# Hyena and adapter kernel: the preparation stage rearranged

**Profile.** One profiled execution on the slowest core, in us unless ns is written; L12 is line 12 of the kernel. 1 busy time (PEld: TensorE's weight loads), 2 busy tenths in 40 slices (PEclk: granted clock), 3 DMA queues, 4 the chain that ended last, 5 costly groups with the idle time before them and its releaser, 6 DMA issues.

```text
span 2404.1 us, 39766 instructions
## 1 busy us (share of the span) xinstructions
PE 2314.3 (96%) x12804; PEld 1601.3 (67%) x12804; DVE 1547.2 (64%) x2187; ACT 843.4 (35%) x1151; POOL 946.2 (39%) x1190
## 2 busy tenths in 40 slices
PE   6679999999999999999999979999999999999998
PEld 2257777777777777644444426777777777777776
DVE  5834444443444344377777757888888888888886
ACT  3334444444444444344444432222222222222222
POOL 2322222222222222200000026777777777777774
PEclk9879999999999999999999989999999999999999
DMA  6634555445554555589999997855666665665663
GB/s 186 218 101 141 181 174 179 147 156 187 175 168 140 170 168 202 230 316 361 358 358 355 359 360 217 252 176 176 179 177 176 176 177 175 177 180 176 178 179 101
DMA packets 180517, 496.60 MB, mean 207 GB/s; under 512 B 19419, under 2 KB 19740, under 8 KB 159332
## 3 DMA queue, kind: packets, MB, share of 16 engines
q1 hardware_dynamic: 150756, 395.10, 51.3%
q10 hardware_dynamic: 29696, 100.68, 11.6%
HBM read 276.27 MB, written 219.43 MB: 206 GB/s over the span
## 4 chain that ended last, share of the span: by engine, by line
PE 52%; DVE 2%; issue 2%; DMA 1%; ACT 0%; DVEq 0%; POOL 0%; SPq 0%; POOLq 0%
PE m_psW L992 7%; PE m_psA L975 6%; PE b_psF L183 5%; PE b_psC L1290 5%; PE b_psF L184 5%; PE b_psO L184 5%; PE b_psO L183 5%; PE b_psO L185 5%; PE b_psF L185 5%; PE b_psP L1304 2%; PE b_psT L1321 2%; DVE m_m L1063 2%; DMA m_xin<-spec 1%; DMA spec<-wide_out 0%; DMA b_fin<-spec 0%
## 5 line engine op out<-in xcount | busy, mean ns | idle before, releaser
L1063 DVE TENSOR_TENSOR m_m<-m_psA,m_spec 128x1024 f32<-128x1024 f32 x256 | 295.4, 1215 | 110.5 <-PE m_psA L975 107.1
L720 POOL TENSOR_TENSOR vl<-v,vh 128x512 fp32r<-128x512 f32 x128 | 165.3, 1291 | 390.0 <-ACT vh L674 390.0
L1254 ACT ACTIVATE b_zh<-b_psT 128x512 fp32r<-128x512 f32 x128 | 76.4, 597 | 641.0 <-PE b_psT L1321 641.0
L992 PE MATMUL m_psW<-m_m,mats 64*64 64x512 f32 x2048 | 249.2, 589 | 0.0
L975 PE MATMUL m_psA<-m_xin,mats 64*64 64x512 f32 x1536 | 204.8, 598 | 11.2 <-DVE m_m L1063 5.5
L183 PE MATMUL psV<-wvh,nth 128*128 128x512 f32 x512 | 213.6, 417 | 0.6 <-DVE ntl L802 0.6
L821 DVE TENSOR_TENSOR gto<-psG,bgr 128x512 f32<-128x512 f32 x128 | 87.6, 685 | 195.4 <-PE psG L185 195.2
L183 PE MATMUL b_psO<-woh,b_oh 128*128 128x512 f32 x512 | 212.2, 414 | 0.0
L183 PE MATMUL b_psF<-wfh,b_zh 128*128 128x512 f32 x512 | 207.6, 406 | 2.8 <-DVE b_zl L1383 2.8
L184 PE MATMUL b_psO<-wol,b_oh 128*128 128x512 f32 x512 | 201.6, 394 | 0.0
L185 PE MATMUL b_psO<-woh,b_ol 128*128 128x512 f32 x512 | 201.4, 393 | 0.0
(11 more groups left out here) (126 smaller groups left out, 4696.4 us busy)
## 6 DMA issues: line engine op xcount, KB each, us to landing
spec<-wide_out SPq DMA_DIRECT2D x64, 1024.0 KB, 9.2
spec<-wide_out ACTq DMA_DIRECT2D x64, 1024.0 KB, 8.5
b_fin<-spec SPq DMA_DIRECT2D x128, 512.0 KB, 4.7
m_xin<-spec SPq DMA_DIRECT2D x30, 2048.0 KB, 11.9
xg<-in_L_attn_x_dram SPq DMA_DIRECT2D x64, 512.0 KB, 6.2
gate_d<-gto SPq DMA_DIRECT2D x32, 1024.0 KB, 3.9
b_gin<-gate_d SPq DMA_DIRECT2D x128, 256.0 KB, 3.6
b_xin<-in_L_attn_x_dram SPq DMA_DIRECT2D x256, 128.0 KB, 3.2
```

The lines of the kernel that those rows point to most:

```text
L720: pool.tensor_tensor(vl[:, t % 2], v[:, t % 2], vh[:, t % 2].bitcast(F32), ALU.subtract).then_inc(v_lo, 1)
L992: mm = pe.matmul(psW[pair % 2][half[slot], q, :], ws[slot][half[q]], m[half[q], pair % RM, part, slot, :], start=part == 0, stop=part == 1)
L1063: dve.tensor_tensor(m[:, (k - 2) % RM, part], psA[k % RA][:], spec[:, par, part], ALU.mult).then_inc(m_done, 1)
```

**Timings so far.**

| | before |
|---|---|
| median of 3 runs | 2402.78 us |
| the profiled execution's own time | 2405.93 us |
| span of its trace | 2404.1 us |
| TensorE busy | 2314.3 us (96%) |
| VectorE / ScalarE / GpSimd busy | 1547.2 / 843.4 / 946.2 us |
| mean granted TensorE clock | 0.985 |
| 0 to 140 us: TensorE busy, by stretches of 20 us | 7.67, 18.10, 15.99, 14.57, 11.96, 14.59, 6.11 us |
| 140 to 400 us: TensorE busy | 19.72 of 20, 40.00 of 40, 200.00 of 200 us |

**Reference program.**

```python
x = L0_attn_x                                    # (8, 2048, 512) f32
z = _layernorm(x)
proj = (z @ in_proj_w + in_proj_b).reshape(8, 2048, 512, 3)
v, x2 = proj[..., 0], proj[..., 2]               # branch 1 is overwritten and never used
v = conv3(v, short_w) + short_b                  # depthwise over the sequence, padding 1
pos = linspace(0, 1, 2048)[:, None]
h = gelu(gelu(pos @ fw1 + fb1) @ fw2 + fb2)      # exact gelu
coefs = (h @ fw3 + fb3).reshape(2048, 512, 2)    # only [..., 1] matters
conv = irfft(rfft(v, 4096) * rfft(coefs[:, :, 1], 4096), 4096)[:, :2048]
x = x + (x2 * conv) @ out_w + out_b
z = _layernorm(x)
x = x + sum_k weights[k] * (z @ W[ids[k]].T + b[ids[k]])   # 8 of 32 adapters
```

**Patch.**

- VectorE reads the filter rows straight from PSUM for all three tap products; the copy `H` and GpSimd's product are gone. `g` has five buffers, `gx` two.
- The short bias is multiplied into `w3` and `b3` once (`w3e`, `b3e`); ScalarE copies `pE` to `e1`, where VectorE multiplied before.
- The low parts of the weights move from VectorE to GpSimd, the projection's bias rows to ScalarE; the places of the splits in the loop and the order of the loads change.
- The moments of the first four x tiles and the normalised first two (`xn`) are made in `prep`.
- The stores of `prep` are awaited in `front`, ahead of the load of the middle's matrices.
- Many tiles of `prep` now lie in the memory of the middle's `xin` and `wide`. Declarations, semaphores and slices that only follow from this are cut below.

```diff
-    def prep(fc):
+    def prep(fc, mc):
...
             LAG = 4
-            HIGH_AT = (6, 8, 12, 15)
-            LOW_AT = (5, 7, 11, 14)
-            S1_AT = (9, 10, 11, 13)
-            S1_LOW_AT = (8, 10, 12, 14)
+            W_AT = (1, 2, 9, 12)
+            W_LOAD_AT = (1, 3)
+            S1_AT = (5, 6, 7, 8)
+            BIAS_AT = 4
+            late, wide_out = mc["xin"], mc["wide"].rearrange("p s b c -> p (s b) c")
+            gy, e1, b3r = late[:, 0, 0:4], late[:, 0, 4:7], late[0:2 * BR, 0, 7:9].rearrange("p a c -> p (a c)")
...
-                sp.dma_start(s1[:], consts["s1"]).then_inc(mats_in, 16)
-                sp.dma_start(s1x[:], consts["s1x"]).then_inc(mats_in, 16)
-                sp.dma_start(bv3[:], in_b.rearrange("(a c) -> a c", a=1).partition_broadcast(P)).then_inc(consts_in, 16)
-                sp.dma_start(fc["ident"][:], consts["ident"]).then_inc(consts_in, 16)
+                sp.dma_start(b3r, fb3.rearrange("(a n) -> a n", a=1).partition_broadcast(2 * BR)).then_inc(w3_in, 16)
+                sp.dma_start(w3, fw3).then_inc(w3_in, 16)
+                sp.dma_start(sbr[:], short_b.rearrange("(a c) -> a c", a=1).partition_broadcast(P)).then_inc(sb_in, 16)
                 for h in range(2):
                     sp.dma_start(fc["xg0"][h * N1:(h + 1) * N1], by_tile(x[0])[h, :, 0:SUB, :]).then_inc(fc["x_in"][0], 16)
+                sp.dma_start(ramp, consts["ramp"].partition_broadcast(2 * BR)).then_inc(rows_in, 16)
+                sp.dma_start(tapr, short_w.rearrange("(o c) a w -> o (c a w)", o=1).partition_broadcast(P)).then_inc(rows_in, 16)
                 for kt in range(2):
                     sp.dma_start(wraw[:, kt], in_w[kt * P:(kt + 1) * P, :]).then_inc(w_in[kt], 16)
+                sp.dma_start(s1, consts["s1"]).then_inc(mats_in, 16)
+                sp.dma_start(s1x[:], consts["s1x"]).then_inc(mats_in, 16)
+                sp.dma_start(bv3[:], in_b.rearrange("(a c) -> a c", a=1).partition_broadcast(P)).then_inc(mats_in, 16)
+                sp.dma_start(fc["ident"][:], consts["ident"]).then_inc(mats_in, 16)
                 for t in range(T):
...
-                        kt = 2 + (3, 6).index(t)
+                    if t in W_LOAD_AT:
+                        kt = 2 + W_LOAD_AT.index(t)
                         sp.wait_ge(w_low, 2 * (kt - 1))
...
-                for i in range(2):
-                    sp.wait_ge(s1_stored[i], 16 * T // 2)
-                for i in range(4):
-                    sp.wait_ge(e0_stored[i], 16 * T // 4)
-                for i in range(3):
-                    sp.wait_ge(e1_stored[i], 16 * len(range(i, T, 3)))
-                sp.wait_ge(consts_in, 32)
-                sp.wait_ge(fc["x_in"][0], 32)
+                sp.wait_ge(mats_in, 64)
...
+                pool.wait_ge(fc["mv_done"], SUB)
+                pool.tensor_tensor(r, fc["mv"][:, 0, :, 1], fc["eps"], ALU.add).then_inc(fc["pow_step"], 1)
+                pool.tensor_tensor(m, fc["mv"][:, 0, :, 0], fc["minus"], ALU.mult).then_inc(fc["pow_step"], 1)
+                pool.wait_ge(fc["pow_step"], 2)
+                pool.tensor_tensor(r, r, fc["power"], ALU.pow).then_inc(fc["pow_step"], 1)
+                pool.wait_ge(fc["pow_step"], 3)
+                pool.tensor_tensor(m, m, r, ALU.mult).then_inc(fc["norm_ready"], 1)
...
-                    pool.tensor_tensor(gy[:, t % 4], H[:, (t + 2) % HR], tap[:, 2], ALU.mult).then_inc(tap2, 1)
-                    if t in S1_LOW_AT:
-                        s1_lows(S1_LOW_AT.index(t))
+                def w_lows(kt):
+                    rows = wraw[:, kt % 2].rearrange("p (c w) -> p c w", w=3)
+                    pool.wait_ge(w_high, 2 * kt + 2)
+                    pool.tensor_tensor(fc["wvl"][:, kt], rows[:, :, 0], fc["wvh"][:, kt].bitcast(F32), ALU.subtract).then_inc(w_low, 1)
+                    pool.tensor_tensor(fc["wgl"][:, kt], rows[:, :, 2], fc["wgh"][:, kt].bitcast(F32), ALU.subtract).then_inc(w_low, 1)
+                w_lows(0)
+                w_lows(1)
+                for k in range(4):
+                    s1_lows(k)
+                w_lows(2)
+                w_lows(3)
...
                 for q in range(TQ):
...
+                act.activation(inside_r[:], inside[:], ACT.Copy).then_inc(masks, 1)
                 for q in range(TQ):
                     act.wait_ge(h2_ps, q + 1)
                     act.activation(h2[:, 1 + q * C:1 + (q + 1) * C], pA[q % 2][:], ACT.Gelu, bias=b2c[:]).then_inc(h2_done, 1)
+                    if q == 1:
+                        act.wait_ge(sliced, 2)
+                        act.activation(b3hl[:], b3s[:], ACT.Copy).then_inc(bias_high, 1)
+                        act.wait_ge(sliced, 3)
+                        act.activation(b3ehl[:], b3e[:], ACT.Copy).then_inc(bias_high, 1)
+                act.wait_ge(rows_in, 32)
+                act.activation(ramp_r[:], ramp, ACT.Copy).then_inc(masks, 1)
+                act.wait_ge(fc["norm_ready"], 1)
+                for t in range(2):
+                    act.activation(fc["xn"][:, t], fc["xg0"][:, t], ACT.Identity, bias=fc["shift"][:, 0, t:t + 1],
+                                   scale=fc["rstd"][:, 0, t:t + 1]).then_inc(fc["xn_done"], 1)
+                def e1_copy(t):
+                    act.wait_ge(c_ps, t + 1)
+                    if t >= 3:
+                        act.wait_ge(e1_stored[t % 3], 16 * (t // 3))
+                    act.activation(e1[:, t % 3], pE[t % 2][:], ACT.Copy).then_inc(e1_done, 1)
...
                 for e in range(T + LAG):
-                    if e < T + 2:
-                        act.wait_ge(H_ps, e + 1)
-                        if e >= HR:
-                            act.wait_ge(g_done, e - HR + 1)
-                        act.activation(H[:, e % HR, :], pA[e % 2][:], ACT.Copy).then_inc(H_done, 1)
+                    if 1 <= e <= T:
+                        e1_copy(e - 1)
                     if e >= LAG:
                         s1_copy(e - LAG)
-                    if e == min(HIGH_AT):
-                        act.wait_ge(mats_in, 32)
-                    if e in HIGH_AT:
-                        kt = HIGH_AT.index(e)
...
+                    if e in W_AT:
+                        kt = W_AT.index(e)
...
+                    if e == min(S1_AT):
+                        act.wait_ge(mats_in, 64)
                     if e in S1_AT:
                         k = S1_AT.index(e)
                         part = slice(k * (T // 4), (k + 1) * (T // 4))
                         act.activation(fc["s1h"][:, part], s1[:, part], ACT.Copy).then_inc(s1_high, 1)
+                    if e == BIAS_AT:
+                        act.wait_ge(mats_in, 64)
+                        bias = bv3[:].rearrange("p (c w) -> p w c", w=3)
+                        act.activation(fc["bvr"][:], bias[:, 0], ACT.Copy)
+                        act.activation(fc["bgr"][:], bias[:, 2], ACT.Copy)
...
                 def filter_rows(e):
-                    if e >= 2:
-                        pe.wait_ge(H_done, e - 1)
-                    where = 0 if e == 0 else 1 if e == T + 1 else 2
+                    if e == 2:
+                        pe.wait_ge(tap0, 1)
+                    if e == 3:
+                        pe.wait_ge(before_done, 1)
+                    if e >= 4:
+                        pe.wait_ge(tap2, e - 3)
                     for h in range(2):
                         cols = h2[:, e + h * T:e + h * T + (N1 - 1) * N2 + 1:N2]
                         pe.matmul(pA[e % 2][h * N1:(h + 1) * N1, :], cols, w3s[:], start=True, stop=False)
+                def filter_bias(e):
+                    where = 0 if e == 0 else 1 if e == T + 1 else 2
                     pe.matmul(pA[e % 2][:], inside_r[:, where], b3hl[:], start=False, stop=True).then_inc(H_ps, 1)
...
                         pe.wait_ge(e1_done, t - 1)
                     for h in range(2):
                         cols = cum[:, t + h * T:t + h * T + (N1 - 1) * N2 + 1:N2]
-                        pe.matmul(pE[t % 2][h * N1:(h + 1) * N1, :], cols, w3s[:], start=True, stop=False)
-                    pe.matmul(pE[t % 2][:], ramp_r[:, t * P:(t + 1) * P], b3hl[:], start=False, stop=True).then_inc(c_ps, 1)
+                        pe.matmul(pE[t % 2][h * N1:(h + 1) * N1, :], cols, w3e[:], start=True, stop=False)
+                def sums_bias(t):
+                    if t == 0:
+                        pe.wait_ge(masks, 2)
+                    pe.matmul(pE[t % 2][:], ramp_r[:, t * P:(t + 1) * P], b3ehl[:], start=False, stop=True).then_inc(c_ps, 1)
...
                 for e in range(T + LAG):
                     if e < T + 2:
                         filter_rows(e)
-                    if e == 0:
-                        pe.wait_ge(cum_done, 1)
-                    if e < T:
-                        sums(e)
-                    if e == LAG:
-                        pe.wait_ge(mats_in, 32)
+                        if e < 2:
+                            filter_bias(e)
```

(203 more changed lines are left out.)

29 lines of the change are left out of this document (5 added, 24 removed).

**Effect.** Change in run time: -0.35%.

| | before | changed |
|---|---|---|
| median of 17 runs | 2406.63 us | 2398.5 us |
| lowest to highest | 2401.62 to 2412.25 us | 2395.43 to 2403.85 us |
| ratio | | 0.9965 (95%: 0.9958 to 0.9972) |
| span of the trace | 2404.1 us | 2402.0 us |
| start of the last copy to `s1o` | 127.22 us | 129.84 us |

A forecast was written before the change was run, and what follows sets the result against it. The prediction took TensorE to bound the kernel from 140 us, and waits between engines and stores to pace `prep`'s loop before. Hand-over 8.5 us plus loop 8 us make 16.5 us saved: 2386 us, range 2372 to 2395 us.

The forecast's parts named there:

- the hand-over to `front` saves 8.5 us: Between the last `s1o` copy and `front`'s first transpose: 9.5 us shrink to about 1 us, saving 8.5 us.
- the loop would start 4 us earlier and owe the hand-over nothing: At the start of `prep`'s loop: the first `s1o` copy comes about 4 us earlier, as the filter starts sooner.
- VectorE keeps five operations and some 4 us a tile: In `prep`'s loop: VectorE's five operations take some 4 us a tile, and it waits no longer for GpSimd.
- the ring exists and takes about 6 us a turn: In `prep`'s loop: ScalarE's copies wait for an `e1` store issued behind the preceding `s1o` store; 6 us a turn.
- Twelve turns take 72 us: In `prep`'s loop: twelve turns of copies and stores at 6 us each take 72 us.
- the last three tiles take some 3 us each outside the ring: At the end of `prep`'s loop: the last three tiles take some 3 us each, outside the ring of store waits.
- the last copy would come near 120 us, 8 us earlier: At the end of `prep`'s loop: the last `s1o` copy starts near 120 us, 8 us earlier than before.
- larger bursts could crowd the queues and make each store land in 6.5 us: Slower case in `prep`'s loop: turns of 9.4 us, loop 40 us longer, about 2426 us; chance of slower 0.04.
- at VectorE's pace the time would be near 2364 us: Faster case in `prep`'s loop: the ring keeps to VectorE's 4 us a tile, giving near 2364 us.
- TensorE is busy without a break from 140 us on: From 140 us on: TensorE is busy without a break and the change leaves that work alone.

The follow-up runs named there:

- e1: Not a run but a tile buffer of `prep`, three deep in the changed kernel; the changed kernel with six instead took 2364.93 us, ratio 0.9817.

**Why the gain was half of what was forecast.**

The main cause of the measured outcome is a ring of waits that the change closed within one turn of the loop, and that swallowed all of its gain there. SyncE issues the store of an `e1` tile only behind that of the preceding `s1o` tile; `e1` has three buffers; and ScalarE, which the change gave the `e1` copy, must see that store landed before the next `e1` copy and the `s1o` copy behind it. One turn takes 6.05 us, where the loop before took 5.6 us a tile and VectorE's work now comes round every 3.5 us when nothing holds it. With the stores issued in the order in which their tiles are made, and nothing else altered, the changed kernel takes 2362.9 us instead of 2398.5. The same reordering gives the kernel before only 5.6 us (2408.13 to 2402.53). So with the ring open the rest of the change together is worth about 40 us (2402.53 less 2362.9). Its parts were not separated further, but VectorE set the pace on both sides: with the stores reordered it was busy 73.0 of the 80 us from 40 to 120 us in the kernel before, and all of the 40 us from 40 to 80 us in the changed one.

The forecast had this ring. What made the gain 8.1 us instead of 16.5 is, above all, two turns of it that took 10 us each, because a weight load stood in the queue ahead of the store that ScalarE waited for; with the loads issued earlier the kernel takes 2390.75 us.

Point by point:

- That the hand-over to `front` saves 8.5 us: it shrank by 8.2 us in the traces, from 9.5 to 1.3. Of its two parts, awaiting the stores later is worth 2.4 us by the medians (2400.86 with them awaited in `prep`); the moments come in the next point.
- That the loop would start 4 us earlier and owe the hand-over nothing: the first copy to `s1o` came 2.8 us earlier (43.03 to 40.27), in five traces with the same start 2.3 to 4.9 us, and at 35.26 us with the moments left in `front`. The moments' 5.8 us at the hand-over were paid for at the start of `prep`, where VectorE waited 3.5 us for x and then worked 2.9 us ahead of what TensorE needed. With moments and norm back in `front` the kernel takes 2396.5 us, no more than 2398.5.
- That VectorE keeps five operations and some 4 us a tile, estimated from the 0.68 us of one that reads PSUM: five times 0.68 is 3.4, so the 4 does not follow from it. The three tap products took 0.84 us each; unlike that operation, they read every third number of a row beside PSUM. The five records add up to 3.99 us, but they overlap, and back to back a tile takes 3.5 us.
- That the ring exists and takes about 6 us a turn: right in mechanism and size, 6.05 us.
- "Twelve turns take 72 us": this is the step that failed. They took 81.0 us, since two carried a 768 KB weight load between the `s1o` store and the stores behind it, and took 10.4 and 10.0 us. With the loads issued before the wait for `s1o` the twelve turns take 75.0 us and the kernel 2390.75 us, 7.75 us less. The diff showed those loads inside the loop, and the forecast put them at nothing.
- That the last three tiles take some 3 us each outside the ring: 8.6 us in all, and 7.0 in three other traces.
- That the last copy would come near 120 us, 8 us earlier: the terms add up to 120.0, which is 7.2 us before 127.22. It came at 129.84.
- That larger bursts could crowd the queues and make each store land in 6.5 us: that held for two turns, not for all. With the order altered the loop moved 298 to 324 GB/s instead of 162 to 180 and was faster, so the traffic was not what held it.
- That at VectorE's pace the time would be near 2364 us: 2362.9 and, with six `e1` buffers, 2364.93. That the two agree so closely is partly luck: the pace was 3.5 us and not 4, and the forecast counted from a median of 3 runs.
- That TensorE is busy without a break from 140 us on: so it was up to 1000 us. In `middle`, from 1000 to 1100 us, it was busy 93.3 of 100 us before the change, and it sat idle for 11.4 us ahead of `back`'s first matmul.

The missed 8.3 us of the two turns and the first copy's 1.2 us make up nearly all of the 9.8 us by which the last copy missed its 120 us. The forecast time was counted from 2402.78 us, the median of 3 runs before the change; 17 runs give 2406.63, and this is 3.9 of the 12.5 us between 2386 and 2398.5.

In the two profiled executions the first transposes come 5.6 us earlier and `middle`'s first matmul 6.0 us (1015.5 to 1009.5), but `back`'s first only 0.2 us (1430.5 to 1430.3). From the one to the other the eight kernels timed here, whose work there is the same, take 415 to 421 us, the changed kernel the longest. Its profiled execution took 2403.85 us, the longest of its 17; the medians lie 8.1 us apart.

**What to carry to other kernels.**

When one queue issues several stores per turn in a fixed order, draw each store's wait back to the engine that has to see it landed: a tile made early but issued behind one made late inherits the late one's delay, and the buffer count no longer tells the slack. Issue each store in the turn in which its tile is made, and keep bulk loads off the spot just ahead of a store that somebody waits for. Work moved into an idle stretch is free only if it stands behind what that stretch's next engine waits for.

**What the runs showed of the hardware.**

- In the changed kernel a 256 KB store landed 3.2 us after its issue at the median and 2.0 us at best, but 6.0 to 6.7 us behind a 768 KB load issued 0.7 to 1.5 us before it. The Trainium skill, DMA: Bandwidth & Descriptors, section Anatomy of one DMA, puts a fixed part of about 2 us beside bytes over 436 GB/s, mostly the receipt of the write, for transfers issued from GpSimd; an estimate by that page is 2.6 us for 256 KB. These stores, issued from SyncE, lie on both sides of that estimate, 2.0 us at best and 3.2 us at the median; no run here issues them from GpSimd.
- VectorE's tap products took 0.84 to 0.85 us each on average when they read PSUM and one SBUF operand. Before, with both operands in SBUF and GpSimd multiplying at the same time, the same products took 1.0 to 1.25 us on average (0.82 to 2.1 us each). In the changed kernel an addition of two SBUF operands took 1.93 us at 101.16 us, beside a GpSimd subtraction from 101.12 to 102.54 us, and 0.67 to 0.70 us in 14 of the other 15 tiles. The Trainium skill, SBUF — State Buffer, section SBUF: two separate sides, says that a VectorE operation with two SBUF inputs and a GpSimd operation that reads SBUF exclude each other; the traces agree.
- GpSimd's power of 4 numbers a lane took 5.14 us in `prep` of the changed kernel, from 21.89 us, while VectorE's running sum of two SBUF operands ran from 21.78 to 26.20 us; with the moments back in `front`, where no running sum is under way, it took 1.03 us. The same section of the Trainium skill's page on SBUF would explain this; no run here varies the sum's operands.
